# A layer of attention and experts on one core: projection rows and base outputs kept in SBUF, zeros sent first, three small pieces of work moved

**Trace summary.** One profiled execution on the slowest core, in us unless ns is written; L12 is line 12 of the kernel. 1 busy time (PEld: TensorE's weight loads), 2 busy tenths in 40 slices (PEclk: granted clock), 3 DMA queues, 4 the chain that ended last, 5 costly groups with the idle time before them and its releaser, 6 DMA issues.

```text
span 972.8 us, 15462 instructions
## 1 busy us (share of the span) xinstructions
PE 895.7 (92%) x4822; PEld 484.9 (50%) x4823; DVE 639.5 (66%) x994; ACT 440.8 (45%) x723; POOL 624.1 (64%) x344
## 2 busy tenths in 40 slices
PE   3676899999989999799999999999999999998698
PEld 2454788878778777433333333333333333322487
DVE  5855655454535667468777687777778777776465
ACT  1551223222222222266666666666666666665100
POOL 2550279833523000089999999999999999999300
PEclk9997999999989999899999999999999999999799
DMA  6798732133361112212121221112332432100462
GB/s 217 210 269 294 246 132 76 49 113 113 113 178 49 44 39 60 69 36 77 44 72 34 61 67 55 53 52 61 98 105 66 109 91 68 39 30 26 130 208 74
DMA packets 128908, 95.57 MB, mean 98 GB/s; under 512 B 33168, under 2 KB 119440, under 8 KB 128848
## 3 DMA queue, kind: packets, MB, share of 16 engines
q1 hardware_dynamic: 112752, 65.04, 23.2%
q10 hardware_dynamic: 11360, 15.08, 4.6%
q0 software_dynamic: 4736, 14.68, 4.6%
HBM read 55.05 MB, written 39.71 MB: 97 GB/s over the span
## 4 chain that ended last, share of the span: by engine, by line
PE 81%; DVE 5%; issue 5%; DMA 4%; SPq 1%; ACT 1%; POOL 1%; ACTq 1%; POOLq 0%; DVEq 0%
PE ps L1241 26%; PE ps_s L1229 11%; PE ps_f L1098 9%; PE ps L1119 9%; PE ps_f L1220 6%; PE ps_s L1293 6%; PE ps_s L1098 4%; PE ps L1195 3%; PE ps_f L1105 2%; PE ps L1187 2%; DMA xt_in<-xd 2%; DMA kd<-wrk 2%; PE ps L1210 1%; PE ps_s L1080 1%; DVE wts L832 1%
## 5 line engine op out<-in xcount | busy, mean ns | idle before, releaser
L922 DVE TENSOR_REDUCE mpart<-ps_f 128x2 f32<-128x1024 f32 x240 | 288.4, 1211 | 116.0 <-PE ps_f L1220 109.4
L694 ACT ACTIVATE big<-ps_s 128x1024 f32<-128x1024 f32 x256 | 261.7, 1022 | 127.8 <-PE ps_s L1229 111.3
L521 POOL TENSOR_TENSOR big<-big 128x1024 f32<-128x1024 f32 x128 | 298.9, 2368 | 6.5 <-ACT big L694 6.1
L1241 PE MATMUL ps<-big,mid 128*64 128x512 f32 x1024 | 278.4, 622 | 4.0 <-ACT r_eq L669 0.4
L526 POOL TENSOR_TENSOR big<-big 128x1024 f32<-128x1024 f32 x64 | 150.9, 2361 | 122.1 <-ACT big L694 121.9
L1229 PE MATMUL ps_s<-QT_r,KT_r 64*128 64x512 f32 x512 | 128.8, 500 | 16.4 <-ACT big L694 11.3
L1229 PEld LDWEIGHTS ps_s<-QT_r,KT_r 64*128 64x128 f32 x512 | 48.1, 184 | 184.3 <-ACT big L694 160.0
L1241 PEld LDWEIGHTS ps<-big,mid 128*64 128x64 f32 x1024 | 51.9, 135 | 98.3 <-issue 97.4
L1220 PE MATMUL ps_f<-KT_r,QT_r 64*128 64x512 f32 x480 | 95.6, 395 | 0.0
L1098 PE MATMUL ps_f<-big_r,xT_hi 128*128 x232 | 76.8, 412 | 0.0
L1119 PE MATMUL ps<-big_r,wrk_r 128*128 x312 | 62.1, 297 | 6.0 <-issue 2.6
(11 more groups left out here) (156 smaller groups left out, 1314.8 us busy)
## 6 DMA issues: line engine op xcount, KB each, us to landing
qd<-wrk SPq DMA_DIRECT2D x16, 512.0 KB, 3.3
mid<-qd SPq DMA_DIRECT2D x32, 256.0 KB, 3.0
cd<-big SPq DMA_DIRECT2D x32, 256.0 KB, 2.1
big<-cd SPq DMA_DIRECT2D x14, 512.0 KB, 5.2
yd<-wrk SPq DMA_DIRECT2D x55, 128.0 KB, 1.7
xt_in<-xd SPq DMA_DIRECT2D x39, 128.0 KB, 2.0
big<-L_ffn_expert_gate_up ACTq DMA_DIRECT2D x4, 1024.0 KB, 5.1
big<-L_ffn_expert_gate_up POOLq DMA_DIRECT2D x4, 1024.0 KB, 6.3
```

The source lines that it names most:

```text
L521: nc.gpsimd.tensor_tensor(o, o, probs[:, kt, :, :], ALU.add).then_inc(t_add, 1)
L694: nc.scalar.activation(probs[:, kt, :, :], ps_s[:, :].rearrange("p (h q) -> p h q", h=2), ACT.Exp, scale=SCALE).then_inc(t_e, 1)
L922: V.tensor_reduce(mpart[:, v % 2, 4 * qt:4 * qt + 4].rearrange("p (e k) -> p e k", k=2)[:, :, kc], ps_f[kc][:, :].rearrange("p (e k) -> p ...
L1241: last = mm(ps_ctx[e * DV:(e + 1) * DV, :], v_nat[:, lu // 4 % 2, kt, :], probs[:, kt, e, :], start=kt == 0, stop=kt == 7)
```

**Old kernel.**

| what | before |
|---|---|
| median of 3 runs | 974.76 us (974.38 to 974.93) |
| profiled execution, its own time | 974.66 us |
| span of that execution, first to last instruction | 972.8 us |
| mean granted TensorE clock, share of full speed | 0.977 |
| busy: TensorE, VectorE, GpSimd, ScalarE | 92%, 66%, 64%, 45% |
| chain that ended last: TensorE's share | 81% |

**Computes.**

```python
xn  = layernorm(x)                              # x: 2 x 1024 x 256, so 2048 tokens, 16 tiles of 128
qkv = xn @ W_attn                               # 16 query heads of 16, 4 key heads of 16, 4 value heads of 64
q, k = rope(q), rope(k)
ctx = softmax(q k^T / 4) v                      # 4 query heads share a key and value head
attn = ctx.reshape(..., 1024) @ W_out + b_out
base = (silu(xn @ base_gate_up[:, :512]) * (xn @ base_gate_up[:, 512:])) @ base_down
w, idx = top_k(softmax(xn @ gate_w), 2)         # 8 experts, two per token, weights divided by their sum
experts = sum over the two chosen e of w_e * FFN_e(xn)      # same form as base
out = x + attn + experts + base
```

**Patch.**

- All 16 projection tiles get their own rows in `big` (`row_out`); `stack` and `v_out` go, and so does the wait of `a_out` for stores. The unused columns are set for every tile, by 16 pairs of memsets.
- SP sends the zeros to `xd` right after the inputs, and loads the first four experts once all stores have landed. ScalarE issues neither any more.
- Twelve places in `big` (`y_base`) take the base outputs; `xt4` moves behind the expert weights. GpSimd and the late row loads wait for the new semaphores `f_yb`.
- VectorE waits for all low parts before the FFN, since the FFN's buffers lie where `roped` does.
- Before attention, the row of maxima of unit 0 is loaded ahead of the last three y stores and without a wait for them. TensorE's wait for the last `ev_y` moves from ahead of the first `scores` to the first `weighted`.
- `route_weights` moves to the end of the FFN; `rows_sum` of tiles 0 and 1 moves behind the attention units. The output product uses four banks.
- The loops over projection tiles and over base tiles are written out.

The core of the diff:

```diff
-        xt4 = big[:, 3 * 2 * WS:3 * 2 * WS + 4 * D].rearrange("p (r d) -> p r d", r=4)
+        xt4 = big[:, RING * 2 * WS + 2 * I:RING * 2 * WS + 2 * I + 4 * D].rearrange("p (r d) -> p r d", r=4)
+        YR = 12
+        y_base = big[:, RING * 2 * WS:RING * 2 * WS + YR * D].rearrange("p (r c) -> p r c", r=YR)
+        row_out = big[:, 0:NT * (NHK + NKV) * ST].rearrange("p (t h c) -> p t h c", t=NT, c=ST)
...
+            sp.wait_ge(s_mem, 1)
+            for q in range(4):
+                k0, k1 = XTILES * q // 4, XTILES * (q + 1) // 4
+                sp.dma_start(xd[TOK + k0 * P:TOK + k1 * P, :].rearrange("(k p) d -> p k d", p=P),
+                             zero[:, :].unsqueeze(1).to_broadcast([P, k1 - k0, D])).then_inc(s_zero, 16)
...
             def store_y(n, h):
                 sp.wait_ge(f_ye, n + 1)
-                sp.dma_start(yd[ds(n * P, P), :], y_sb[:, h, :]).then_inc(f_ys[h], 16)
+                if isinstance(n, int) and n < NT:
+                    sp.dma_start(yd[n * P:(n + 1) * P, :], y_base[:, n % YR, :]).then_inc(f_yb[n % YR], 16)
+                else:
+                    sp.dma_start(yd[ds(n * P, P), :], y_sb[:, h, :]).then_inc(f_ys[h], 16)
+            for h in range(2):
+                sp.wait_ge(a_qst[h], 48 * (NT // 2))
+            for e in range(RING):
+                load_expert(e)
+                store_y(e, e % 2)
+            for n in range(RING, NT - 3):
+                store_y(n, n % 2)
...
             store_max(0)
-            for n in (NF - 4, NF - 3, NF - 2, NF - 1):
-                store_y(n, n % 2)
-            for h in range(2):
-                sp.wait_ge(f_ys[h], YS_ALL[h])
+            store_y(NF - 4, (NF - 4) % 2)
             load_max(0)
             store_max(1)
+            for n in (NF - 3, NF - 2, NF - 1):
+                store_y(n, n % 2)
...
-            nc.gpsimd.memset(stack[:, :, :, MCOL:], 0.0).then_inc(s_mem, 1)
-            pool.wait_ge(s_mem, 3)
-            nc.gpsimd.memset(stack[:, :, NH:, MCOL:MCOL + 1], 1.0).then_inc(s_mem, 1)
+            for t in range(NT):
+                nc.gpsimd.memset(row_out[:, t, 0:NHK, MCOL:], 0.0).then_inc(s_fill, 1)
+                pool.wait_ge(s_fill, 2 * t + 1)
+                nc.gpsimd.memset(row_out[:, t, NH:NHK, MCOL:MCOL + 1], 1.0).then_inc(s_fill, 1)
...
             for h in range(2):
                 pool.wait_ge(f_ys[h], YS_ALL[h])
+            for r in range(YR):
+                pool.wait_ge(f_yb[r], YB_ALL[r])
...
-            def a_out(t, h, stored):
+            def a_out(t, h):
                 act.wait_ge(a_vg, t + 3)
-                act.wait_ge(a_qst[h], stored)
                 act.wait_ge(a_ro, t + 3)
...
+            dve.wait_ge(a_lo, 2 * NT)
             low_xT(0, 0)
...
                 if n:
-                    dve.wait_ge(f_ys[(n - 1) % 2], (n - 1) // 2 * 16 + 16)
                     ev_y(n - 1, (n - 1) % 2)
...
             ev_y(NF - 1, (NF - 1) % 2)
+            route_weights()
...
-                if lu == UNITS - 2:
-                    route_weights()
-                    dve.wait_ge(s_bias, 16)
-                    rows_sum(0)
-                    rows_sum(1)
...
-                if t >= 2:
-                    rows_sum(t)
+                rows_sum(t)
...
+                    if lu == 0:
+                        pe.wait_ge(f_ye, NF)
...
-            pe.wait_ge(f_ye, NF)
             pe.wait_ge(t_red, 32)
...
-                if t >= 2:
-                    pe.wait_ge(o_done, t - 1)
+                if t == 0:
+                    pe.wait_ge(t_red, 16 * UNITS)
+                if t >= 4:
+                    pe.wait_ge(o_done, t - 3)
```

More of the change, by code:

```diff
@@ L202, in build @@
         f_htp, f_ht, f_y, f_ye = sem("f_hT_in_psum"), sem("f_hT_ready"), sem("f_y_in_psum"), sem("f_y_evacuated")
+        f_yb = [sem(f"f_base_y_stored{i}") for i in range(YR)]
         f_ys = [sem(f"f_y_stored{i}") for i in range(2)]
@@ L246, in build @@
         ADDS = [1, 1, 2, 2, 3, 4, 5, 6]
-        YS_ALL = [16 + 16 * ((NF + 1 - h) // 2) for h in range(2)]
+        YS_ALL = [16 + 16 * ((XTILES + 1 - h) // 2) for h in range(2)]
+        YB_ALL = [16 * ((NT - 1 - r) // YR + 1) for r in range(YR)]
         def base_part(q):
@@ L278, in _ @@
             sp.dma_start(bias[:, :], b_out.partition_broadcast(P)).then_inc(s_bias, 16)
-            for b in range(B):
+            sp.wait_ge(s_mem, 1)
[4 more added lines that the diff above has]
+            for t in range(NT):
+                b, tb = divmod(t, TB)
+                rows = slice(tb * P, (tb + 1) * P)
                 qb = qd[b * PAIRS * L:(b + 1) * PAIRS * L, :].rearrange("(c t) e -> t c e", c=PAIRS)
@@ L326, in _ @@
                 store_y(NT - 3 + h, 1 - h)
-            move_xy(18, NT)
+            for n in (NT, NT + 1):
+                load_x(n + 2, n % 2)
+                store_y(n - 1, (n + 1) % 2)
+            move_xy(16, NT + 2)
             def load_q(v):
@@ L342, in load_v @@
                              vd[g // 2 * L:(g // 2 + 1) * L, g % 2 * DV:(g % 2 + 1) * DV].rearrange("(t p) c -> p t c", p=P)).then_inc(t_v[g % 2], 16)
-            for h in range(2):
-                sp.wait_ge(a_qst[h], 16 + 48 * (NT // 2))
             sp.wait_ge(f_xtp, NT)
@@ L583, in a_out @@
-                nc.scalar.activation(lg[:, ds(t, 1), :], bank[3 + h][:, NKV * DV:VG_COLS].unsqueeze(1), ACT.Copy).then_inc(a_vev, 1)
+                nc.scalar.activation(row_out[:, t, NHK:, :], bank[3 + h][:, 0:NKV * DV].rearrange("p (h c) -> p h c", c=ST), ACT.Copy)
+                nc.scalar.activation(lg[:, t, :], bank[3 + h][:, NKV * DV:VG_COLS], ACT.Copy).then_inc(a_vev, 1)
             a_xT_out(0, 0)
-            for q in range(4):
-                for h in range(2):
-                    t = 2 * q + h
-                    a_xT_out(t + 1, 1 - h)
-                    a_out(t, h, 16 + 48 * q)
-                    if h == 0:
-                        std_of(8 + 2 * q, 2)
-                if q < 3:
-                    raw, hi, _ = base_part(q)
+            for t in range(NT):
+                if t + 1 < NT:
+                    a_xT_out(t + 1, (t + 1) % 2)
+                a_out(t, t % 2)
+                if t % 2 == 0 and t + 9 < NT:
+                    std_of(8 + t, 2)
+                if t in (1, 3, 5):
+                    raw, hi, _ = base_part(t // 2)
@@ L786, in ev_y @@
                 dve.wait_ge(f_y, n + 1)
-                V.tensor_copy(y_sb[:, h, :], bank[6][:, 0:D]).then_inc(f_ye, 1)
+                base_tile = isinstance(n, int) and n < NT
+                V.tensor_copy(y_base[:, n % YR, :] if base_tile else y_sb[:, h, :], bank[6][:, 0:D]).then_inc(f_ye, 1)
             steps = [0]
@@ L904, in _ @@
                     part()
-            n0 = len(between)
+            for n in range(len(between), NT + 1):
+                gate_silu(n, n % 2)
+                low_hT(n - 1, (n - 1) % 2)
+                gate_up(n, n % 2)
+                low_xT(n + 1, (n + 1) % 2)
+                if n > YR:
+                    dve.wait_ge(f_yb[(n - 1) % YR], 16)
+                ev_y(n - 1, (n - 1) % 2)
+            n0 = NT + 1
             with dve.Fori(0, (NF - TAIL - n0) // 2) as i:
@@ L1061, in _ @@
             pe.wait_ge(s_win, 32)
-            with pe.Fori(0, NT // 4 - 1) as i:
-                for j in range(4):
-                    a_xT_in(i * 4 + (j + 1), (j + 1) % 4)
-                    a_project(i * 4 + j, j % 2)
-            for t in range(NT - 4, NT):
+            for t in range(NT):
                 if t + 1 < NT:
```

95 lines of the change are left out of this document (33 added, 62 removed).

**Predicted.** TensorE's own work was taken to bound nearly all of 85 to 885 us, leaving three gaps to gain from. 10.0 - 0.5 + 6.0 + 12.1 = 27.6 off 974.66 gives 947.1 us; range 941 to 956.

**Outcome.** New time over old: 0.9725, so faster.

| | before | after |
|---|---|---|
| median of 4 runs | 974.57 us (973.99 to 974.93) | 947.10 us (946.16 to 950.43) |
| ratio, 95% interval | | 0.9725 (0.9704 to 0.9747) |
| profiled execution: time, span | 974.66, 972.8 us | 946.16, 944.0 us |
| mean granted TensorE clock | 0.977 | 0.991 |
| last FFN evacuation (start) | 404.4 us | 394.1 us |

The change takes 27.5 us off the median and 28.8 off the span of the profiled execution. The last two rows divide that: 10.3 us lie ahead of the last FFN evacuation, 18.5 behind it.

The account below looks back on a forecast made before the run.

Parts of the forecast that it names:

- Projections: ScalarE's projection evacuations without store waits: 2.3 to 2.5 us a tile instead of 2.9, tile 15 at 65.4, gain 3.7.
- Zeros: Zero stores off ScalarE ahead of the first tanh; with projections and new wait, 10.0 us gained together.
- held at the start: Rival: GpSimd's memsets hold VectorE 3.6 us, or zeros delay base weights up to 7.0; 950 to 957 us, 17%.
- Padding: Sixteen memset pairs on GpSimd may hold VectorE's statistics step at the start: nothing to 3.6 us, taken as 0.5 lost.
- New wait and first tile: VectorE waits for GpSimd's last low part before the FFN, costing 0.4 us; first tile keeps the low clock.
- rival of the higher clock: Shorter TensorE pause before the FFN may no longer lower the clock; 940.5 to 944.5 us, 12%.
- Base outputs: Twelve places instead of two remove a wait that ends nothing in the chain: 0.
- Seam: Between FFN and attention: first scores 4.0 us earlier through the earlier maxima load, plus 2.0 of clock, 6.0 gained.
- End: Last attention units: with routing weights and row sums moved out, TensorE finishes attention 12.1 us earlier.
- the step's own or late code: Rival at the end: the step itself brings the 11.25 us, so the 12.1 vanishes, 959; within "only part moves", 8%.
- two more PSUM banks: Output product: the extra banks cover row sum 0's hold until 907.8; without that cover up to 7 us come back.
- Slower: Rival: straight code for projection tiles brings five late fetches in series, up to 7.0 us each; 982 us, 3%.

Follow-up runs that it names:

- store_wait: Changed kernel with ScalarE's evacuation of each projection tile again waiting for the stores of the tile two before: 956.69 us.
- two_banks: Changed kernel with two PSUM banks instead of four in the output product: 951.14 us.
- rows_back: Changed kernel with the two row sums alone back in attention unit 30, routing weights staying behind the FFN: 955.28 us.
- kinds: Changed kernel with three small VectorE steps added in attention (reciprocal in unit 22, two-input product in 26, constant addition in 30): 953.38 us.
- zeros_act: Changed kernel with the zero stores back on ScalarE, behind a wait for all q, k and v stores and ahead of the first tanh: 960.12 us.

**Why the prediction was right, and where it was not.**

The time, 947.1 against 947.10, is nearer than its terms. In the profiled execution the parts come to 28.8 where the sum has 27.6: 10.3 for 9.5 ahead of the last FFN evacuation, 6.4 for 6.0 at the seam, 12.1 for 12.1 at the end. That the median meets the sum to a tenth is luck, as the front scatters by 6 us. Point by point:

- *Projections.* The cause is shown (no wait on a store is left; store_wait brings them back). The term was 3.7 and measured 3.05, which already holds the later start that the sum carries under padding. I let tile 10 start at 53.5, taking the stage up to tile 8 as unmoved. Its rotation came 0.85 late, of which ScalarE's first transposed copy shows 0.57 (15.79 for 15.22; padding and zeros, below), and the last rotation step took 1.01 instead of the 0.68 of the earlier trace rows, so its evacuation started at 54.68. From there the step was 2.27 a tile, at the lower end of the 2.3 to 2.5 I had worked out.
- *Zeros.* The prediction gave their place ahead of the stores no cost outside the rival "held at the start". They had one: ScalarE's second base weight issue takes 0.58 to 1.12 us in the nine kernels with the zeros first (0.80 in after) and 0.49 in the four with the zeros late or on ScalarE. So the zeros do delay something at the start, by 0.1 to 0.6 us; but the rival's wait for base weights that land up to 7.0 late is not there: by the profile of after ScalarE waits for no transfer ahead of the first tanh.
- *Padding.* Taken 0.5, measured 0.25 at the normalisation (8.94 for 8.69), in the middle of "nothing" and one memset. The bound of 3.6 fell because the pairs have gaps.
- *New wait and first tile.* The first low part waits for GpSimd as said. I kept the low clock for the whole first tile. In the profiled execution it rose in the middle, which made up for the 0.8 us by which TensorE started it late; the sum of the first three terms less the padding, 9.5, then measured 10.4. In two_banks the low clock did last, and tile 1 came at 75.28, 9.0 earlier than before. In rows_back the rival of the higher clock came true: the granted clock is 1.00 for the whole first tile, and tile 1 comes at 72.50, 11.8 earlier. Over the six executions with the same front code the gain ahead of the last FFN evacuation is 6.1 to 12.0, on average 9.5 from the fronts given above, where the sum has 10.0 - 0.5. So this term is right in the mean and its agreement to a tenth is chance.
- *Base outputs.* Taken as 0. No run of its own, and the scatter of the front would hide anything under some us. The trace before supports the 0: VectorE's idle time ahead of its 55 evacuations of FFN outputs, 51.1 us, ended each time with TensorE and never with a store.
- *Seam.* 6.0: 4.0 of waiting and 2.0 of clock. From the last FFN evacuation to VectorE's first spread of a denominator it measured 6.4 (before to after), and undoing it alone 5.8. The clock part is 1.8 to 2.4.
- *End.* 12.1, measured 12.1 by the start of output tile 0 less the other two terms (28.8 - 10.3 - 6.4); undoing it alone costs 12.9, of which 0.6 is the first pair of output tiles, 7.71 us instead of 7.10 at the low clock behind the pause. That some 1.2 us of the 12.1 come from the clock of the last products is in the term's size, but the prediction did not name it. Row sum 0 was to be held for 7.2 us and was for 7.23. The rival "the step's own or late code" is refuted by kinds. That the cover was "two more PSUM banks" was overrated: the row allowed up to 7 us without them, two_banks shows 0.8, since VectorE passes tile 0 only 0.6 us after TensorE first wants that bank back.
- *Slower*, five late code fetches: nothing of the kind is in the trace. From tile 1 on no evacuation of the straight code waited for anything but VectorE, and tile 0's wait of 4.08 for TensorE stands beside one of 4.05 before the change.

**What to carry to other kernels.**

A VectorE step of two SBUF inputs, or a small step with a constant, can last as long as GpSimd has additions back to back; put such steps where GpSimd stands, or give GpSimd a gap, and look whether the step ends with GpSimd's row before blaming its size. A long store issue on a compute engine's queue costs its whole length in front of that engine's next work, and the length itself can grow (7.44 us before, 11.87 in zeros_act). Where one fixed row (here the last FFN evacuation) divides the span, edits behind it can be read to a tenth of a microsecond from single executions, while the part ahead of it scattered by 6 us in this kernel.

**What was not expected of the hardware.**

GpSimd keeps VectorE out over several instructions: 11.29 us over additions of 2.34 each, but only 0.2 us over memsets with a semaphore wait between them. The indirect DMA that GpSimd issues from 878.97 to 879.94 in rows_back lets a step of 0.42 through that starts 0.16 into it; steps that start 0.41 (before) and 0.63 (rows_back) into such an issue are held over the additions behind it, though by the profile these had not begun. The moment at which TensorE's clock rises in the first FFN tile differs between executions of the same front code (near 71.9 in after, near 74.9 in two_banks). In rows_back it does not fall there at all, though TensorE stands 3.24 us ahead of the tile in all three. With the later low stretches this made 4.2 us of front between after and two_banks. A DMA issue of 0.49 us on ScalarE takes up to 1.12 while SP's queue holds 5 MB of zeros.
